# Gated slot attention and feed-forward on 8 cores: the output transposed by DMA, Wo's product at the end of the step, norms moved between engines

## What was changed

- The output of step u - 1 is transposed by a DMA from SBUF to SBUF in place of TensorE and a copy by VectorE, and its product with Wo stands at the end of step u, after the items.
- VectorE does the output's norm and then the residual sum of step u - 2 directly after the masking of S, ahead of the logits' softmax, in every step.
- x1's norm is applied by ScalarE, for step u - 2, in place of GpSimd.
- The states' products (pe_D) stand after the items m[0] and m[1]; VectorE does p2 ahead of the states' sums; GpSimd scales the states ahead of the gate.
- The gates' product is ahead of the transposes of p2, and one item stands between each of the two pairs that follow.
- The transposed load of x1's first group is cut into four, at steps 5 to 8. The loads of x and of Wo are cut into pieces too. Keys are transposed by DMA from step 2 on in place of step 4.
- Some w1 items use other PSUM banks in the last step.

```diff
+            def out_transpose(u):
+
+                e.wait_ge(S["dv_on"], 4 * u + 4)
+                if u >= 1:
+                    e.wait_ge(S["pe_A"], u)
+                e.dma_start(out=ofm[:], in_=otm[:].rearrange("p r h f -> p (r h f)"), transpose=True
+                            ).then_inc(S["d_oT"], 16)
+
+            def store_x1(u):
+                e.wait_ge(S["ac_x1f"], u + 1)
+                e.dma_start(out=x1f_h.ap()[u * 128:(u + 1) * 128, :], in_=x1f[:]).then_inc(S["d_sxf"], 16)
+
             decay(0)
             for u in range(NU):
-                if KD <= u + 2 < NU and has_update(u + 2):
-                    key_transpose(u + 2)
+                if u >= 1:
+                    out_transpose(u - 1)
                 if u >= 2:
                     e.wait_ge(S["dv_res"], 2 * (u - 1))
                 e.dma_start(out=xres[u % 2][:], in_=x_h.ap()[u * 128:(u + 1) * 128, :]
                             ).then_inc(S["d_xres%d" % (u % 2)], 16)
+                if 2 <= u < NU - 2 and has_update(u + 2):
+                    key_transpose(u + 2)
                 if u + 1 < NU and has_update(u + 1):
                     decay(u + 1)
-                if u >= 1:
-                    e.wait_ge(S["po_x1f"], u)
-                    e.dma_start(out=x1f_h.ap()[(u - 1) * 128:u * 128, :], in_=x1f[:]).then_inc(S["d_sxf"], 16)
-                if u == 8:
-                    e.wait_ge(S["d_sxb"], 16 * 4)
-                    e.dma_start(out=x1t[:], in_=x1b_h.ap()[0:512, :], transpose=True).then_inc(S["d_x1t"], 16)
-
-            e.wait_ge(S["d_w2c"], 16 * 16)
-            e.wait_ge(S["pe_fill"], idx[("v", NU - 1, 1)] + 1)
-            e.dma_start(out=w2[0][:], in_=w2b_h.ap()[:, 0:8, :]).then_inc(S["d_w2_0"], 16)
+                if u < 2:
+                    key_transpose(u + 2)
+                if u == NU - 1:
+
+                    e.wait_ge(S["d_w2c"], 16 * 16)
+                    e.wait_ge(S["pe_fill"], idx[("v", NU - 1, 1)] + 1)
+                    e.wait_ge(S["d_oT"], 16 * (NU - 1))
+                    e.dma_start(out=w2[0][:], in_=w2b_h.ap()[:, 0:8, :]).then_inc(S["d_w2_0"], 16)
+                if u >= 2:
+                    store_x1(u - 2)
+                if 5 <= u < 9:
+                    i = u - 5
+                    e.wait_ge(S["d_sxb"], 16 * (i + 1))
+                    e.dma_start(out=x1t[:, :, i * 128:(i + 1) * 128], in_=x1b_h.ap()[i * 128:(i + 1) * 128, :],
+                                transpose=True).then_inc(S["d_x1t"], 16)
+            out_transpose(NU - 1)
+            store_x1(NU - 2)
...
-                e.tensor_scalar(x1f[:], x1p[:], sml[:, 41:42], sml[:, 45:46], ALU.subtract, ALU.mult
-                                ).then_inc(S["po_x1f"], 1)
-                e.wait_ge(S["po_x1f"], u + 1)
+                e.tensor_scalar(sml[:, 46:47], sml[:, 41:42], sml[:, 45:46], -1.0, ALU.mult, ALU.mult
+                                ).then_inc(S["po_nm"], 1)
...
                 if has_update(u):
                     n = updates_before(u)
                     e.wait_ge(S["dv_hkT"], n + 1)
...
                                     .broadcast_to([128, 4, 2, 64]), ALU.mult).then_inc(S["po_hkc"], 1)
                     e.wait_ge(S["po_hkc"], n + 1)
                     e.tensor_copy(hkb[:], hkc[:].rearrange("p h a m -> p (h a) m")).then_inc(S["po_hkb"], 1)
+                    e.wait_ge(S["dv_hv"], n + 1)
+                    e.wait_ge(S["d_ebc%d" % (u % 2)], 16 * eb_uses[u])
+                    e.tensor_tensor(hvb[(u + 1) % 2][:], hvt[:], ebc[u % 2][:].rearrange("p (r a) -> p r a", a=1)
+                                    .broadcast_to([128, 2, 256]), ALU.mult).then_inc(S["po_hvb"], 1)
+                e.wait_ge(S["dv_Z"], u + 1)
+                e.tensor_tensor(sml[:, 36:40], sml[:, 4:8], sml[:, 4:8], ALU.mult).then_inc(S["po_zz"], 1)
+                e.wait_ge(S["po_zz"], 2 * u + 1)
+                e.tensor_scalar(sml[:, 8:12], sml[:, 36:40], 256.0 * EPS, 0.0, ALU.mult, ALU.add).then_inc(S["po_zz"], 1)
+                if u >= 2:
+                    x1_stats(u - 2)
+                    x1_norm(u - 2)
+                if u + 1 < NU:
+                    gate_P(u + 1)
+                if u % 4 == 3 and u // 4 + 2 < NC:
+                    load_x(u // 4 + 2, 4, 8, 2)
...
 
-            def out_transpose(u):
-                e.wait_ge(S["dv_on"], 4 * u + 4)
-                for i in range(8):
-                    k = tr(psb[2][:, i * 128:(i + 1) * 128], otm[:, i // 4, i // 2 % 2, (i % 2) * 128:(i % 2) * 128 + 128],
-                           i == 0, i == 7)
-                k.then_inc(S["pe_oT"], 1)
-
             def out_product(u):
-                e.wait_ge(S["dv_oTe"], u + 1)
+                e.wait_ge(S["d_oT"], 16 * (u + 1))
                 if u == 0:
-                    e.wait_ge(S["d_wo"], 16)
+                    e.wait_ge(S["d_wo"], 16 * 8)
                 for hvc in range(8):
                     for half in range(2):
                         k = mm(ps[4 + half][:], ofm[:, hvc, :], wo[:, hvc, half * 512:(half + 1) * 512],
...
                 k.then_inc(S["pe_S"], 1)
 
                 if u < KD:
-                    if u >= 2:
-                        e.wait_ge(S["dv_res"], 2 * (u - 1))
                     for i in range(8):
                         k = tr(psb[4][:, i * 128:(i + 1) * 128], k_[:, u % 4, i, :], i == 0, i == 7)
                     k.then_inc(S["pe_kT"], 1)
...
                     k = mm(ps[3][:, h * 64:(h + 1) * 64], smk[:, h, :], pp[u % 2][:, h * 64:(h + 1) * 64],
                            start=is_first(u) and h == 0, stop=h == 3, skip_group_check=True)
                 k.then_inc(S["pe_L"], 1)
+                product(m[0])
+                if u + 1 == NU:
+                    e.wait_ge(S["dv_res"], 2 * (u - 1))
+                product(m[1])
 
                 if has_update(u):
                     if u < KD:
                         e.wait_ge(S["dv_kt"], u + 1)
                     else:
                         e.wait_ge(S["d_kT%d" % (u % 4)], 16 * kt_uses[u])
-                        e.wait_ge(S["dv_res"], 2 * (u - 1))
+                        e.wait_ge(S["dv_res"], 2 * (u - 1) - 1)
                     for h in range(4):
                         for kc in range(2):
                             mm(ps[4][:, (2 * h + kc) * 64:(2 * h + kc + 1) * 64],
                                ktm[u % 4][:, 2 * h + kc, :],
                                pp[u % 2][:, h * 64:(h + 1) * 64], start=True, stop=True)
                     e.wait_ge(S["ac_fill"], idx[("v", u, 1)] + 1)
+                    if u >= 2:
+                        e.wait_ge(S["dv_res"], 2 * (u - 1))
                     for h in range(4):
                         k = mm(ps[5][(h % 2) * 64:(h % 2) * 64 + 64, (h // 2) * 256:(h // 2) * 256 + 256],
                                pp[u % 2][:, h * 64:(h + 1) * 64], vt[u % 2][:, h * 256:(h + 1) * 256],
                                start=True, stop=True)
                     k.then_inc(S["pe_D"], 1)
-                product(m[0])
-                product(m[1])
-                if u >= 1:
-                    out_transpose(u - 1)
-                if f[1] is not None:
-                    product(f[1])
+                product(f[1])
+                if u + 1 < NU:
+                    if u >= 1:
+                        e.wait_ge(S["dv_on"], 4 * u)
+                    gates(u + 1)
 
                 e.wait_ge(S["dv_p2"], u + 1)
                 for i in range(4):
                     k = tr(psb[3][:, i * 128:(i + 1) * 128],
                            (p2 if i < 2 else pp[u % 2])[:, (i % 2) * 128:(i % 2) * 128 + 128], i == 0, i == 3)
                 k.then_inc(S["pe_T"], 1)
-                if u >= 1:
-                    if has_update(u):
-                        e.wait_ge(S["dv_hv"], updates_before(u) + 1)
-                    out_product(u - 1)
-                if u + 1 < NU:
-                    gates(u + 1)
+                product(f[2])
 
                 e.wait_ge(S["dv_PP"], u + 1)
                 for pr in range(2):
...
                                pt[hh * 64:hh * 64 + 64, 256 + pr * 128:256 + (pr + 1) * 128],
                                pt[hh * 64:hh * 64 + 64, pr * 128:(pr + 1) * 128], start=True, stop=True)
                 k.then_inc(S["pe_W"], 1)
-                product(f[2])
+                if f[3] is not None:
+                    product(f[3])
 
                 if u + 1 < NU:
                     e.wait_ge(S["ac_enb"], u + 2)
+                if u >= 1:
+                    e.wait_ge(S["dv_on"], 4 * u)
                 if not is_first(u):
                     e.wait_ge(S["po_hvb"], updates_before(u))
                     for pr in range(2):
...
                                vt[u % 2][:, h * 256:(h + 1) * 256], start=is_first(u) and pr == 0, stop=pr == 1,
                                skip_group_check=True)
                     k.then_inc(S["pe_O"], 1)
-                if f[3] is not None:
-                    product(f[3])
```

(186 more changed lines are left out.)

## What the kernel has to compute

```python
def _layernorm(x, axis=-1, eps=1e-5):
    m = jnp.mean(x, axis=axis, keepdims=True)
    v = jnp.var(x, axis=axis, keepdims=True)
    return (x - m) / jnp.sqrt(v + eps)

# attention: B,T,D = 16,2048,1024; H=4, K=V=256, M=64
q = silu(x @ Wq); k = silu(x @ Wk); v = x @ Wv            # by head
f = log_sigmoid(x @ Wf) / 8;  s = 1 - exp(f)
def step(carry, inp):                                      # over t
    hk, hv = carry
    ge = jnp.exp(g_t)                                      # g = f
    hk = hk * ge[:, :, None, :] + k_t[..., :, None] * s_t[..., None, :]
    p = softmax(jnp.einsum('bhk,bhkm->bhm', q_t * scale, hk))
    hv = hv * ge[..., :, None] + s_t[..., :, None] * v_t[..., None, :]
    o_t = jnp.einsum('bhm,bhmv->bhv', p, hv)
    return ((hk, hv), o_t)
o = o * rsqrt(mean(o * o, axis=-1) + 1e-5) * g_norm_w      # by head
x1 = _layernorm(x + o.reshape(b, t, H * V) @ Wo)

# feed-forward, DFF = 4096
hidden = x1 @ W1 + b1
imag = w_imag * sin(theta + hidden * 0.1)
phase = cos(theta) * w_real + sin(theta) * w_imag
act = relu(hidden + phase * imag * 0.1)
y = _layernorm(x1 + act @ W2 + b2)
```

## Baseline

| | |
|---|---|
| median of 3 runs | 1531.36 us (1528.2 to 1817.48) |
| profiled execution | 1527.64 us |
| its span, slowest core | 1526.0 us (cores 1517.5 to 1526.0) |
| TensorE busy | 1482.5 us (97%) |
| VectorE busy | 691.4 us (45%) |
| ScalarE busy | 565.0 us (37%) |
| GpSimd busy | 519.2 us (34%) |
| chain of waits, TensorE's share | 88% |
| DMA engines busy, 350 to 510 us | 66%, 130 GB/s |

### Its profile

How to read it: one execution, slowest core, us unless ns; L and a number is a source line. 1 busy time by engine, 2 the same in 40 slices (tenths; PEclk the granted TensorE clock), 3 DMA queues, 4 the chain that set the end, 5 groups by cost and what they waited for, 6 DMA issues and landing times.

```text
span 1526.0 us, 25321 instructions; the slowest of 8 cores (1517.5 to 1526.0 us)
## 1 busy us (share of the span) xinstructions
PE 1482.5 (97%) x8240; PEld 713.5 (47%) x8240; DVE 691.4 (45%) x1357; ACT 565.0 (37%) x1095; POOL 519.2 (34%) x817
## 2 busy tenths in 40 slices
PE   5999998999999999999999999999999999999997
PEld 2454554555555554444444444444444444444443
DVE  0155443444454446662562552543642642733632
ACT  1565555555655555630230330320320421411310
POOL 2056665665666666642202202103102102003012
PEclk9999999999999999999999999999999999999998
DMA  9936769655757578797003013022021031031001
GB/s 151 150 78 122 127 123 124 153 112 129 131 120 140 113 128 144 159 234 231 27 6 120 15 36 103 0 68 71 1 70 69 1 84 55 1 97 70 15 28 56
DMA packets 105549, 139.63 MB, mean 92 GB/s; under 512 B 72878, under 2 KB 77004, under 8 KB 103500
## 3 DMA queue, kind: packets, MB, share of 16 engines
q1 hardware_dynamic: 92748, 95.54, 24.7%
q0 software_dynamic: 12672, 42.47, 17.1%
HBM read 114.89 MB, written 50.36 MB: 108 GB/s over the span
## 4 chain that ended last, share of the span: by engine, by line
PE 88%; DVE 3%; DMA 3%; issue 2%; POOL 1%; SPq 1%; ACT 1%; DVEq 0%; POOLq 0%; ACTq 0%
PE ps L497 28%; PE ps L678 26%; PE ps L472 12%; PE ps L517 7%; PE ps L488 5%; PE ps L662 2%; DMA xc<-xt 2%; PE ps L480 1%; PE ps L455 1%; DVE otm L735 1%; PE ps L624 1%; PE ps L670 1%; SPq L273 1%; PE ps L502 1%; PE ps L540 1%
## 5 line engine op out<-in xcount | busy, mean ns | idle before, releaser
L497 PE MATMUL ps<-x1t,w 128*128 128x512 bf16 x2048 | 446.1, 379 | 1.5 <-DVE uu L720 1.4
L497 PEld LDWEIGHTS ps<-x1t,w 128*128 128x128 bf16 x2048 | 199.5, 98 | 240.9 <-issue 2.8
L917 ACT ACTIVATE sn<-ps,fwork 128x512 bf16<-128x512 f32 x256 | 175.8, 687 | 250.8 <-PE ps L497 236.7
L720 DVE SCALAR_TENSOR_TENSOR uu<-sn,fwork,ps 128x512 bf16<-128x512 bf16 x256 | 190.9, 746 | 121.3 <-ACT sn L917 121.3
L435 POOL TENSOR_TENSOR small<-small 128x1 f32<-128x1 f32 x31 | 6.0, 193 | 645.1 <-DVE yp L841 645.1
L678 PE MATMUL ps<-w,acl 128*128 128x512 bf16 x928 | 205.0, 379 | 0.0
L678 PE MATMUL ps<-w,ach 128*128 128x512 bf16 x928 | 205.0, 379 | 0.0
L1021 ACT ACTIVATE junky<-yp 128x1024 bf16<-128x1024 f32 x31 | 32.8, 1057 | 406.3 <-DVE yp L841 393.4
L841 DVE SCALAR_TENSOR_TENSOR yp<-ps,xr 128x512 f32<-128x512 f32 x64 | 41.7, 689 | 257.1 <-PE ps L678 229.1
L678 PEld LDWEIGHTS ps<-w,ach 128*128 128x128 bf16 x928 | 90.9, 98 | 109.4
L678 PEld LDWEIGHTS ps<-w,acl 128*128 128x128 bf16 x928 | 90.8, 98 | 109.5
(11 more groups left out here) (130 smaller groups left out, 1578.1 us busy)
## 6 DMA issues: line engine op xcount, KB each, us to landing
xres<-x SPq DMA_DIRECT2D x32, 512.0 KB, 8.8
x1f_scr<-x1f SPq DMA_DIRECT2D x32, 512.0 KB, 3.8
xr<-x1f_scr SPq DMA_DIRECT2D x32, 512.0 KB, 3.4
y<-yp SPq DMA_DIRECT2D x31, 512.0 KB, 3.3
xc<-xt POOLq DMA_DIRECT2D x8, 1024.0 KB, 9.7
x1b_scr<-x1f POOLq DMA_DIRECT2D x32, 256.0 KB, 6.7
w2b_scr<-w POOLq DMA_DIRECT2D x16, 512.0 KB, 9.2
w<-w POOLq DMA_DIRECT2D x16, 512.0 KB, 13.0
```

The lines of the kernel that those rows point to most:

```text
L497: k = mm(out[:], w1[f // 8][:, f % 8, dc, :], x1t[:, dc, :], start=dc == 0, stop=dc == 7)
L720: v.scalar_tensor_tensor(uu[m % 2][:], sn[m % 2][:], CC[:, f:f + 1], ps[bank[n]][:], ALU.mult, ALU.add).then_inc(S["dv_u"], 1)
L917: act(sn[m % 2][:], src[:], AF.Sin, scale=0.1, bias=BS[:, f:f + 1]).then_inc(S["ac_fill"], 1)
```

## Measured

Slower: a run takes 3.1% more time than it did.

The changed kernel is slower: by the comparison it takes 1.0314 times as long as the kernel before (95% interval 1.0290 to 1.0337), about 48 us more.

The account below looks back on a forecast made before the run. TensorE was taken to bound the kernel where the change acts. The terms, 13 - 4.5 + 1.5, gave 10 us over 1528, about 1538; the prediction was 1537 us, 8 times in 10 within 1510 to 1556.

Parts of the forecast that it names:

- the new transposes: Output's DMA transposes, before the Wo product: landing 8.5 us after issue; busy DMA may use up the slack, adding 1 to 2 us.
- the order on VectorE: Attention steps: residual before logits delays the gate's eviction; next item starts about 0.4 us later, 11 to 14 us over 28 steps.
- the saved wait for the states: x1's transposed load, cut in four, stops blocking the decay's small transfers; 4.5 us of TensorE's wait goes.
- the eight transposes: Output transposes leaving TensorE's queue in each attention step: 0.45 us a step, some 14 us over 32 steps, gained on paper.
- The end of the attention: Last four steps: the gate's item is evicted ahead of the exponential, so little effect was expected there.

## Review

### Why the prediction was wrong

**The main cause, missed.** The change cuts each load of x from the third on into pieces and issues the second half a step later; this late issue is the main cause of the slower time. The forecast was 1537 us and the time is 1577: the forecast named the new transposes, the order on VectorE and the saved wait for the states, and had no term for the loads of x. Leaving that cost at nothing, without a reason, is the step that failed. The second half of each load is issued by GpSimd behind the scaling of the states, x1's statistics and the gate's product. These instructions run in order, so a load that waits for no data of theirs is still sent only some 4.3 us ahead of its use (issue from 536.2 us, use at about 540.6), and the pieces take a median of 7.6 us to land. TensorE waited 34.0 us for x in seven waits, against 1.5 us in one before. After one of these waits, of 4.62 us, the granted clock was 0.50, so that eight matmuls took 3.57 us and not 1.89. Six of the waits lie in the steps that begin with a new group of 512 tokens; these six steps are 39.4 us longer together.

With both halves issued together and all else of the change kept, the kernel took 1546.0 us, inside the range of the forecast. With the loads cut and the second half issued late in the kernel before, and nothing else changed, that kernel went from 1529.1 to 1563.2 us. Both show the cause, one by taking it away and one by adding it; and as the loads were cut in both, it is the late issue and not the cutting that costs the time.

It could have been read beforehand. In the kernel before, the one load and the gate's product of the next step stand so on GpSimd, and the first use of x so on TensorE:

```profile
488.67 0.67 POOL L321 DMA_DIRECT2D xc<-xt  x1
...
500.31 0.73 POOL L340 TENSOR_TENSOR pp<-ge,enb 128x256 bf16<-128x256 f32 x1 [0.71 <-ACT enb L933]
...
506.11 1.89 PE L472 MATMUL ps<-xc,wk_s 128*128 128x512 bf16 x8
```

The load took 8.4 us or more to landing. Issued at 488.67 us it had 17.4 us for that; behind the gate's product, which ends at 501.04, it has 5.1.

**VectorE's order: right in mechanism and near in size.** The forecast said that the residual, put ahead of the logits, delays the eviction of the gate's item and makes the item behind it start about 0.4 us later in the step, in spite of the transposes that left. It starts at 6.56 us in place of 6.25, and the step takes 18.77 us in place of 18.45. The logits come 0.70 us later in the step (4.11 us into it in place of 3.41), where the forecast had 0.93. Over 28 steps it made 11 to 14 us of this; at 0.32 us a step it is 9. Evicting the gate's item first, with the loads mended, took 12 us off and brought the step to 18.02. That is 0.43 us a step below the kernel before, close to the 0.45 at which the forecast put the eight transposes.

**The saved wait: right.** The forecast said that the transposed load of x1, cut in four, would no longer hold up the decay's small transfers, and that TensorE's wait of 4.5 us for the states would go. In the kernel before, that one load held SyncE's queue for 12.85 us, from 231.43 us on. The step in which TensorE had waited took 25.1 us before; all its neighbours, and the same place after, take 18.5 to 18.8. With 6.6 us it was worth somewhat more than the 4.5 of the forecast. That the cut alone did it is read from the traces; no run changed it alone.

**The end of the attention: mis-sized.** The forecast expected little there. From the start of step 28 (of steps 0 to 31) to the first product of W2 the changed kernel takes 7.9 us more than the kernel before, and 10.9 us more with the loads of x mended. Of this, one wait is plain in the last step (TensorE's timeline of the changed kernel):

```profile
702.32 6.12 PE L543 MATMUL ps<-wo_s,ofm 128*128 128x512 bf16 x16 [3.65 <-DMA ofm<-otm]
```

The Wo product waits 3.65 us for the transposed output and then runs at a granted clock of 0.55 (702 to 708 us), in 6.12 us where it takes 3.62 in other steps: 6.15 us together. This transpose took 15.0 us to land, the longest of the 32. TensorE also waits longer for VectorE's part of the first products of W1, the w1 tails (6.7 us against 3.8 before), which comes behind norm and residual; no run took these apart.

**Contention by the new transposes: present, small at first.** The forecast gave it 1 to 2 us. The transposed output landed in a median of 7.4 us, no later than the keys' did before (8.5), and the changed kernel has one wait for it, the 3.65 us above. The waits grew as the step became shorter: 6.4 us with the loads mended, 12.3 us with the eviction mended too. The kernel with both mended has the shortest step of all, 18.02 us, and still takes 1534 us, not less than the kernel before. Up to the start of step 28 it gains 1.6 us on the kernel before, where 0.43 us a step and the 6.6 us saved would make over 18: six of its seven waits for the transposed output lie there, 9.9 us, and twice the Wo product behind one took 5.30 us and not 3.62. The end of the attention, 7.6 us longer, makes a loss of it. Whether other transfers or the in-order SyncE queue made those transposes late was not tried.

### To carry to other kernels

A load's place in its issuing engine's order of instructions is part of its deadline: count from what stands ahead of it in that order to the first use, and compare with the time to landing, for each piece by itself. Where TensorE is the bound, a missed deadline can cost more than the wait: here the matmuls behind five of six such waits ran at half the clock. And before work is taken off TensorE or moved on another engine, look at the slack of the chain beside it. Here the chain through VectorE and ScalarE had 0.54 us of slack; 0.45 us of transposes taken away would have left it just enough, but with the residual put into it as well it showed as a wait of 0.70 us.

### What was unexpected of the hardware

The wait of 4.62 us for x was followed by a granted clock of 0.50 for 3 us and 0.60 for the next 3, and the wait of 3.65 us for the transposed output by 0.55 for 6 us; a busy TensorE had 1.00 right ahead of the first. After the wait of 2.20 us for x it was 1.00. With the 32 transposes of the output, two more of the keys and the loads cut into pieces, the packets of the DMA queues rose from 105,549 to 145,148, yet the median time to landing of the keys' transposes went down, from 8.5 to 7.5 us. They are also issued at another place of the step, and with the step of 18.02 us the median was 8.7 us.
